# Router products turned round, layer 0's first three blocks made one, and layer 1's GpSimd sums taken two sequences ahead

### What is the reference?

```python
def _layernorm(x, axis=-1, eps=1e-05):
    m = jnp.mean(x, axis=axis, keepdims=True)
    v = jnp.var(x, axis=axis, keepdims=True)
    return (x - m) / jnp.sqrt(v + eps)
...
x = L0_attn_x
xn = _layernorm(x, axis=-1)
s = _L0_attn_ref(xn, ...)
g = _silu(_L0_ffn_ref(xn, ...))   # softmax(xn @ gate_w + gate_b), top 2 of 8 experts
x = x + s * g
xn = _layernorm(x, axis=-1)
s = _L1_attn_ref(xn, ...)
g = _silu(_L1_ffn_ref(xn, ...))   # argmax(xn @ wr + br), one of 8 experts
x = x + s * g
xn = _layernorm(x, axis=-1)
s = _L2_attn_ref(xn, ...)
g = _silu(_L2_ffn_ref(xn, ...))   # top 2 of xn @ gate_w.T + gate_b
x = x + s * g
... # layer 3 has no experts
```

### What does the change do?

Three things change. A router product had the tokens (128 columns of `xnT`) as stationary weights and streamed the 8 router columns past them. Now a copy of the router padded with zeros to 32 columns is stationary and 128 tokens stream past; the four tiles of a sequence write four groups of 32 partitions of one PSUM bank, ScalarE copies that out, and one transpose brings the logits back to tokens on partitions. Layer 0's load, norm and weight turns become `first_block`: statistics follow the loads, the root is taken in two halves, dense idle turns run on TensorE ahead of the work, eight loads move to ScalarE's queue, and the zeroing of `slots` to SyncE's. In layer 1, ScalarE's and GpSimd's first half of `g` runs two sequences ahead instead of one. The small blocks ahead of the norms of layers 1 and 2 go into those norms.

```diff
-def setup_block(k, loads):
-    nc = k.nc
+def first_block(k, gate_w, logits, xn, loads, turned, work):
+
+
+    nc, NB, E = k.nc, k.NB, EXPERTS
+    HALF, RING = NB // 2, 4
...
+        spread, router_wide = st.sb("spread", [P, 2, P]), st.sb("router_wide", [P, 32])
+        turn_ps, spread_ps, idle_ps, logit_ps = k.banks[0:2], k.banks[2:4], k.banks[4], k.banks[5:7]
+        w_ps = [k.banks[7], k.banks[4]]
...
+        late = len(loads) - 8
 
         @block.sync
         def _(sp):
             src = k.i["L0_attn_x"].rearrange("b (t p) d -> p (b t) d", p=P)
-            for b in range(k.NB):
+            for b in range(NB):
                 sp.dma_start(tiles(k.x, b), src[:, b * TPS:(b + 1) * TPS, :]).then_inc(k.x_in[b], 16)
-            fetch(k, sp, 0, loads)
+            fetch(k, sp, 0, loads[:late])
+            sp.wait_ge(zeroed, 1)
+            per = k.slots.shape[0] // P // SLOT_FILLS
+            for j in range(SLOT_FILLS):
+                dst = k.slots[j * per * P:(j + 1) * per * P, :].rearrange("(p n) d -> p n d", p=P)
+                zeros = k.g[:].rearrange("p t d -> p (t d)")[:, 0:per * ROW].rearrange("p (n d) -> p n d", d=ROW)
+                sp.dma_start(dst, zeros).then_inc(k.slots_zeroed, 16)
...
+            link(nc.gpsimd.memset(router_wide[:], 0.0))
+
+        @block.scalar
+        def _(act):
+            fetch(k, act, 0, loads[late:])
+            act.wait_ge(filled, 1)
+            for h in range(2):
+                act.wait_ge(collected, (h + 1) * HALF)
+                nc.scalar.activation(half(root, h), half(mv, h)[:, :, 1], ACT.Sqrt, bias=k.eps[:]).then_inc(rooted, 1)
+            for b in range(NB + 1):
+                if b < NB:
+                    act.wait_ge(flipped, b + 1)
+                    nc.scalar.copy(cols(k.xnT, b), turn_ps[b % 2][:]).then_inc(moved, 1)
+                if b == 1:
+                    ready(k, act, 0)
+                    act.wait_ge(filled, 10)
+                    nc.scalar.copy(router_wide[:, 0:E], gate_w[:]).then_inc(router_placed, 1)
+                if b >= 1:
+                    act.wait_ge(routed, b)
+                    if b >= 3:
+                        act.wait_ge(scored, b - 2)
+                    nc.scalar.copy(spread[:, (b - 1) % 2, :], spread_ps[(b - 1) % 2][:, 0:P]).then_inc(lifted, 1)
...
+            def measure(b):
+                dve.wait_ge(k.x_in[b], 16)
+                for t in range(TPS):
+                    ins = nc.vector.bn_stats(stat[:, b % RING, t, :], k.x[:, b * TPS + t, :])
+                ins.then_inc(measured, 1)
+
+            def collect(b):
+                dve.wait_ge(measured, b + 1)
+                for t in range(TPS):
+                    ins = nc.vector.bn_aggr(mv[:, b * TPS + t, :], stat[:, b % RING, t, :])
+                ins.then_inc(collected, 1)
+
+            def invert(h):
+                dve.wait_ge(rooted, h + 1)
+                dve.wait_ge(collected, (h + 1) * HALF)
+                inverse_root(nc, link, half(rstd, h), half(root, h), half(mv, h)[:, :, 1], half(newton, h))
+
+            def normalize(b):
+                for t in range(TPS):
+                    tile = b * TPS + t
+                    ins = nc.vector.tensor_scalar(xn[:, tile, :], k.x[:, tile, :], mv[:, tile, 0:1], rstd[:, tile:tile + 1],
+                                                  ALU.subtract, ALU.mult)
+                ins.then_inc(normed, 1)
+
+            link = Link(dve, chain)
             nc.vector.memset(k.g[:], 0.0).then_inc(zeroed, 1)
-
-        @block.scalar
-        def _(act):
-            act.wait_ge(zeroed, 1)
-            act.wait_ge(k.x_in[k.NB - 1], 16)
-            per = k.slots.shape[0] // P // SLOT_FILLS
-            for j in range(SLOT_FILLS):
-                dst = k.slots[j * per * P:(j + 1) * per * P, :].rearrange("(p n) d -> p n d", p=P)
-                src = k.g[:].rearrange("p t d -> p (t d)")[:, 0:per * ROW].rearrange("p (n d) -> p n d", d=ROW)
-                act.dma_start(dst, src).then_inc(k.slots_zeroed, 16)
+            for b in range(HALF):
+                measure(b)
+                if b >= 1:
+                    collect(b - 1)
+            measure(HALF)
+            collect(HALF - 1)
+            invert(0)
+            normalize(0)
+            normalize(1)
+            for b in range(HALF, NB - 1):
+                collect(b)
+                measure(b + 1)
+            collect(NB - 1)
+            normalize(2)
+            invert(1)
+            for b in range(3, NB):
+                normalize(b)
+            ready(k, dve, 0)
+            dve.wait_ge(filled, 6)
+            work(dve, Link(dve, worked))
+            for n, (dst, pieces) in enumerate(turned):
+                dve.wait_ge(w_flipped, n + 1)
+                nc.vector.tensor_copy(dst, w_ps[n][:, 0:len(pieces) * P]).then_inc(w_taken, 1)
...
+            for h in range(2):
+                dve.wait_ge(scored, (h + 1) * HALF)
+                nc.vector.tensor_copy(half(logits, h), logit_ps[h][:].rearrange("p (t e) -> p t e", e=32)[:, :, 0:E]).then_inc(read, 1)
+
+        @block.tensor
+        def _(pe):
+            def turn_rows(b):
+                pe.wait_ge(normed, b + 1)
+                if b >= 2:
+                    pe.wait_ge(moved, b - 1)
+                turn(nc, turn_ps[b % 2], [xn[:, b * TPS + t, :] for t in range(TPS)], k.ident).then_inc(flipped, 1)
+
+            def route(b):
+                if b == 0:
+                    pe.wait_ge(router_placed, 1)
+                pe.wait_ge(moved, b + 1)
+                if b >= 2:
+                    pe.wait_ge(lifted, b - 1)
+                for t in range(TPS):
+                    tile = b * TPS + t
+                    ins = nc.tensor.matmul(spread_ps[b % 2][t * 32:(t + 1) * 32, 0:P], router_wide[:],
+                                           k.xnT[:, tile * P:(tile + 1) * P], start=True, stop=True)
+                ins.then_inc(routed, 1)
+
+            def gather_logits(b):
+                pe.wait_ge(lifted, b + 1)
+                at = b % HALF * P
+                nc.tensor.transpose(logit_ps[b // HALF][:, at:at + P], spread[:, b % 2, :], k.ident[:]).then_inc(scored, 1)
+
+            def keep_busy(times):
+                for _ in range(times):
+                    turn(nc, idle_ps, [k.ident[:]] * TPS, k.ident)
+
+            pe.wait_ge(filled, 3)
+            for b in range(1, HALF + 1):
+                pe.wait_ge(collected, b)
+                keep_busy(3)
+            keep_busy(6)
+            for b in range(NB + 2):
+                if b < NB:
+                    turn_rows(b)
+                if b == 2:
+                    ready(k, pe, 0)
+                    for n, (dst, pieces) in enumerate(turned):
+                        turn(nc, w_ps[n], pieces, k.ident).then_inc(w_flipped, 1)
+                if 1 <= b <= NB:
+                    route(b - 1)
+                if b >= 2:
+                    gather_logits(b - 2)
 
 
...
-                if based:
-                    first_half(0)
-                for b in range(NB):
-                    if based and b + 1 < NB:
-                        first_half(b + 1)
-                    pool.wait_ge(scaled, b + 1)
...
+            if based:
+                first_half(0)
+                first_half(1)
+            for b in range(NB):
+                if based and b + 2 < NB:
+                    first_half(b + 2)
+                pool.wait_ge(scaled, b + 1)
+                if x_again:
+                    pool.wait_ge(k.x_in[b], 32)
+                nc.gpsimd.tensor_tensor(tiles(k.x, b), tiles(k.x, b), tiles(k.s, b), ALU.add).then_inc(added, 1)
...
+            if decay is not None:
+                ready(k, act, 1)
+                nc.scalar.activation(decay, decay, ACT.Sigmoid).then_inc(decayed, 1)
             if top == 2:
                 first_half(0)
+                if based:
+                    first_half(1)
             for b in range(NB):
-                if top == 2 and b + 1 < NB:
+                if based and b + 2 < NB:
+                    first_half(b + 2)
+                elif top == 2 and not based and b + 1 < NB:
                     first_half(b + 1)
...
+                if top == 2:
+                    act.wait_ge(summed, b + 1)
...
-            for b in range(NB):
-                act.wait_ge(turned, b + 1)
-                nc.scalar.copy(cols(k.xnT, b), turn_ps[b % 4][:]).then_inc(moved, 1)
+            for b in range(NB + 1):
+                if b < NB:
+                    act.wait_ge(turned, b + 1)
+                    nc.scalar.copy(cols(k.xnT, b), turn_ps[b % 3][:]).then_inc(moved, 1)
+                if E and b >= 1:
+                    act.wait_ge(routed, b)
+                    if b >= 3:
+                        act.wait_ge(scored, b - 2)
+                    nc.scalar.copy(spread[:, (b - 1) % 2, :], spread_ps[(b - 1) % 2][:, 0:P]).then_inc(lifted, 1)
...
+            if gate_n is not None:
+                dve.wait_ge(gate_turned, 1)
```

(150 more changed lines are left out.)

### Where does the old version spend its time?

The page is one execution under the profiler, slowest core; times in us unless marked ns, Lnnn a source line. Parts: engine busy times, 40 slices in busy tenths (PEclk is TensorE's granted clock), DMA queues, the critical chain, the costliest instruction groups (busy, mean ns, idle before and its releaser), DMA issues. The chain is left out here.

```text
span 2140.2 us, 45861 instructions
## 1 busy us (share of the span) xinstructions
PE 1834.4 (86%) x16582; PEld 1221.8 (57%) x16582; DVE 1348.0 (63%) x3964; ACT 1204.2 (56%) x2499; POOL 470.8 (22%) x552
## 2 busy tenths in 40 slices
PE   4487896558688999999999999999894489999988
PEld 3365896437665555555565555555783244445557
DVE  4777222643366777777777777775666567777625
ACT  1355455234437777777777777775234116666653
POOL 0263354363511212222200000000264200000000
PEclk9999998678889999999999999999897559999989
DMA  3410775146660000000000000020685224224001
GB/s 140 120 41 25 246 266 186 36 147 235 209 212 23 12 12 12 11 12 14 12 4 2 2 2 2 2 59 10 213 279 178 69 86 127 75 84 131 7 2 40
DMA packets 119966, 178.90 MB, mean 84 GB/s; under 512 B 16312, under 2 KB 76832, under 8 KB 119296
## 3 DMA queue, kind: packets, MB, share of 16 engines
q1 hardware_dynamic: 108400, 148.66, 21.7%
q0 software_dynamic: 10912, 22.53, 3.2%
q10 hardware_dynamic: 432, 4.79, 0.5%
HBM read 68.97 MB, written 45.72 MB: 54 GB/s over the span
## 5 line engine op out<-in xcount | busy, mean ns | idle before, releaser
L1945 ACT ACTIVATE t_p<-t_p,t_low 128x512 f32<-128x512 f32 x512 | 370.4, 723 | 198.6 <-DVE t_low L2011 198.4
L2011 DVE CUSTOM_DVE_ANT_0 t_p<-bank,L_skewed 128x512 f32<-128x512 f32 x512 | 333.1, 688 | 201.7 <-PE bank L1830 200.9
L2363 ACT ACTIVATE alibi_p<-pair 128x1024 f32<-128x1024 f32 (+1 forms) x192 | 168.1, 883 | 122.2 <-PE pair L2250 121.7
L1847 PEld LDWEIGHTS pair<-ident,t_p 64*128 64x128 f32 x4096 | 167.6, 139 | 79.0 <-issue 60.5
L2105 POOL COPY t_wide<-t_inverse 128x512 f32<-128x512 f32 x64 | 39.3, 614 | 706.7 <-DVE t_inverse L2027 706.7
L2422 DVE CUSTOM_DVE_ANT_0 alibi_junk<-bank,alibi_later 128x512 bf16<-128x512 f32 (+1 forms) x256 | 150.5, 622 | 63.9 <-PE bank L2262 61.1
L1847 PE MATMUL pair<-ident,t_p 64*128 64x64 f32 x4096 | 177.4, 224 | 1.6 <-ACT t_p L1945 0.3
L1830 PE MATMUL bank<-t_k_hi,t_q_hi 64*128 64x512 f32 x512 | 139.8, 538 | 3.5 <-DVE t_low L2011 3.5
L1797 PE MATMUL pair<-t_hT,L_wo 64*128 64x512 f32 x256 | 134.1, 604 | 0.9 <-DVE t_hT L2034 0.8
L2262 PE MATMUL bank<-alibi_k_aug,alibi_q_aug 32*128 32x512 f32 (+1 forms) x256 | 102.3, 519 | 33.3 <-DMA alibi_k_aug<-aug_k 15.5
L1793 PE MATMUL bank<-L_wv,xnT 64*128 64x512 f32 x240 | 125.5, 603 | 0.0
(11 more groups left out here) (564 smaller groups left out, 4571.4 us busy)
## 6 DMA issues: line engine op xcount, KB each, us to landing
L0moe_w<-L_packed SPq DMA_DIRECT2D x43, 578.0 KB
L2moe_w<-L_skewed SPq DMA_DIRECT2D x43, 450.0 KB, 3.1
L1moe_w<-L_packed SPq DMA_DIRECT2D x27, 578.0 KB, 3.5
alibi_q_aug<-aug_q SPq DMA_DIRECT2D x8, 1024.0 KB, 7.6
alibi_k_aug<-aug_k SPq DMA_DIRECT2D x8, 1024.0 KB, 7.8
L_skewed<-bias_table SPq DMA_DIRECT2D x16, 448.0 KB, 9.9
slots<-g ACTq DMA_DIRECT2D x3, 1560.0 KB, 10.2
L1norm_rows<-answers SPq DMA_DIRECT2D x8, 512.0 KB, 4.2
```

The lines of the kernel that those rows point to most:

```text
L1847: ins = nc.tensor.transpose(turn_ps[r][:, at:at + HALF], p[rows[r], u % RING, j * P:(j + 1) * P], k.ident[rows[r], rows[r]])
L1945: nc.scalar.activation(p[:, u % RING, :], p[:, u % RING, :], ACT.Exp, bias=low[:, u % 16:u % 16 + 1], scale=-1.0, accum_out=sums[:, n % 2, ...
L2011: nc.vector.tensor_tensor_reduce(out=p[:, u % RING, :], in0=score_ps[h][:], in1=skewed[:, (n % PAIRS) * 2 + h, start:start + SEQ], scale=- ...
L2363: nc.scalar.activation(p[:, u % P_RING, :, 0:w], flip_ps[u % 2][:, :, 0:w], ACT.Exp).then_inc(expd, 1)
```

### How fast was the old version?

| | |
|---|---|
| time, median of 3 runs | 2145.12 us (2143.41 to 2146.64) |
| the profiled execution | 2141.94 us, its span 2140.2 us |
| busy share | TensorE 86%, VectorE 63%, ScalarE 56%, GpSimd 22% |
| TensorE busy, 0 to 18.9 us, 18.9 to 51.2 us, 51.2 to 55.4 us | 0 us, 20.16 us, 1.30 us |
| granted clock in layer 1's norm, 361.5 to 388 us, to 408.2 us, to 422.1 us | 0.50, 0.71, 0.81 |

### What was expected?

The prediction took order and waiting, not any engine's total, to set the time where the change acts. Gains of 22 + 8.5 + 2.6 + 2, about 35 us, gave 2110 us, range 2102 to 2121 us.

### What happened to the run time?

The kernel now needs 1.2% less time.

The changed kernel takes 2123.25 us (median of four runs, 2118.83 to 2124.66), and the kernel before took 2145.88 us beside it. The ratio is 0.9882, with a 95% interval of 0.9846 to 0.9917. The forecast was 2110 us in 2102 to 2121. The kernel is faster, by 22.6 us where 35 were forecast, and the median lies 2.25 us above the range.

A forecast was written before the change was run, and what follows sets the result against it.

The forecast's parts named there:

- The sum: Layer 0, merged block: the route starts at 33 us in place of 55.5, 22 us gained.
- the early end of the range given: Layer 0, TensorE: the 72 idle transposes were to end near 19 to 24 us.
- the turns, router products and gathers: Layer 0, eight sequences: 8 to 11 us at TensorE's fast pace, partly behind VectorE.
- The account of TensorE: Layer 0: 72 idle transposes take some 17 us if TensorE stays slow, about 11 us once it runs fast.
- Layer 1's loop: Two ahead, VectorE's wait for GpSimd goes; period falls from 4.31 to about 2.9 us, six periods give 8.5 us.
- VectorE's four pieces: Layer 1's loop: VectorE's work of 1.05, 0.61, 0.78 and 0.31 us, said to leave a period of about 2.9 us.
- The small blocks: Ahead of the norms of layers 1 and 2: the two small blocks give 2.6 us.
- The router products in layers 1 and 2: Both norms: new router products give 2 us, less the added copy and transpose.
- The reason given: Layer 1's last router products ran slow, 0.21 us each; streaming 128 columns should keep TensorE fast.

### Why was the prediction right on the side and 13 us too hopeful?

**Main cause.** The time fell because layer 0's first three blocks became one. With the three old blocks put back and all else as changed, the kernel took 1.0006 times the time of before (0.9978 to 1.0034), against 0.9882 for the whole change, and layer 0's route started at 55.8 us again. Of the 21.6 us that the change gained there (55.5 to 33.9), 6.0 belong to the new form of the router products (with the old form in the merged block the route started at 39.9 us) and 15.6 to the order of work: statistics start at 5.1 us, with the loads, instead of 18.9.

**Layer 0.** The prediction put the route at 33 us, and it came at 33.9. The sum was right, in part by luck: the idle turns ended at 19.9 us, the early end of the range given, and the turns, router products and gathers behind them took 13.3 us, not 8 to 11. The account of TensorE was wrong: it took the idle turns as a price paid for the fast pace. With them taken out the route started at 33.7 us, since the router's copy holds TensorE until 22 us in any case. That copy waits in ScalarE's list behind the root of the second half.

**Layer 1's loop.** The prediction added up VectorE's four pieces at the durations they had with no GpSimd sum beside the multiply-adds, got a period of 2.9 us (its pieces add up to 2.75), and counted 8.5 us. This is the first step that failed. The period is 3.81 us, because the sum that no longer makes VectorE wait now runs at the same time as its multiply-adds, and four of those take 2.22 us instead of 1.14. With the first half of `g` only one sequence ahead again they took 1.14 us, and the way from the first scaling to the root 37.05 us against 33.8: the gain is 3.2 us. The kernel before had shown the cost: its first eight multiply-adds, with a sum beside them, took 3.20 us. The Trainium skill says on its page "SBUF — State Buffer", under "Who interferes with whom", that a VectorE instruction with two SBUF inputs contends with a GpSimd instruction that reads SBUF. The trace agrees, and here it is VectorE that pays: 1.1 us more for its four, while the sum goes from 1.26 to 1.31 us.

**The small blocks.** 2.6 us were counted for taking out the two small blocks, and the gaps they left did shrink by that: from layer 0's last expert product to the first scaling 11.3 us became 9.5, and from the last issue of layer 1's answers to the first load of `g` 4.1 us became 3.3. But the turn ahead of layer 2 was moved, not only removed: its copy went to the head of VectorE's list, where it waits for GpSimd to clear the padded tile. This is the second step that failed, as the moved work was not priced at all. Layer 2's norm took 29.2 us from first gate to root, 21.7 before. With the clearing put first in GpSimd's list it took 22.0 us, and the stretch from the first load of `g` to the route fell from 57.6 to 50.2 us.

**The router products in layers 1 and 2.** Here the term was too small: 2 us were counted, and from root to route layer 1 gained 3.65 us and layer 2 1.0 us. In layer 2 the logits came 3.2 us sooner, but the block ends with fills and stores of bias rows behind ScalarE's copies, and these came only 1.0 us sooner. The reason given, that streaming 128 columns keeps TensorE fast, is half of it: in a run with the old form, 8 streamed columns, in all three norms the granted clock fell to 0.50 in layers 0 and 1, though TensorE stayed busy (14.12 of 14.90 us in layer 0). In layer 2 of that run it stayed at 1.00, so the 8 columns alone do not decide it. The other half was missed. Four tiles that go to four groups of 32 partitions are multiplied at the same time: eight passes take 0.42 us, and 1.06 us when all are sent to the same 32 partitions. The page "TensorE: Matmul & The Clock Gate" of the Trainium skill advises, under "Why this matters for your kernels", to put small outputs at different multiples of 32 PSUM partitions so that they use distinct column groups. The trace agrees, at 2.5 times.

**What is left.** Read from the traces, the terms come to 24.5 us where 35 were counted: 21.6 in layer 0, 3.2 in the loop, 2.6 in the gaps, 4.6 from root to route, less 7.5 in layer 2's norm. The lead at layer 2's route was 22.8 us; at the end of the profiled execution it was 17.3. 4.1 us of that loss went in layer 3's attention, which the change does not touch (see the last section).

### What carries over to other kernels?

When a wait between two engines is removed, price their instructions as they run side by side, not as they ran in turn: here more than half of what the longer look-ahead was to give went that way (3.2 us came of 8.5). An instruction that moves to the head of an engine's list brings along what it waits for, so look up where its producer stands in the other engine's list (here 7.3 us behind the block's start). A product with few output rows is cheap if its tiles go to different 32-partition groups of PSUM: eight passes took 0.42 us instead of 1.06. And see what ends a block before counting a gain inside it: of 3.2 us at layer 2's logits, 1.0 us reached the next block.

### What did the runs show of the hardware?

Layer 3's attention, the same instructions in each kernel, took 311 to 330 us from run to run, as the granted clock (1.00 is 2.4 GHz, 0.50 is 1.2) fell late in it or not. Rows of windows of the kernel before, and of the changed kernel with layer 1's first half of `g` one sequence ahead again. The columns are the stretch in us, its length, busy us and instructions of TensorE, its weight loads, VectorE, ScalarE and GpSimd, then the granted clock, DMA share and GB/s:

```profile
2020.70:2040.70 20.00, 18.29 (x313) 9.85 (x310) 2.89 (x10) 15.01 (x21) 0.00 (x0) 1.00 0.03 9
2040.70:2060.70 20.00, 20.00 (x330) 11.54 (x330) 2.88 (x9) 15.60 (x20) 0.00 (x0) 1.00 0.01 2
```

```profile
2002.80:2022.80 20.00, 18.52 (x285) 9.57 (x282) 2.58 (x8) 13.38 (x18) 0.00 (x0) 0.83 0.03 9
2022.80:2042.80 20.00, 20.00 (x184) 10.05 (x180) 2.20 (x8) 8.45 (x11) 0.00 (x0) 0.50 0.01 2
```

TensorE was busy for all of the second 20 us in both, yet got through 330 instructions in one and 184 in the other. From the first product of p and v to the cut of the gate's weights the two took 313.6 and 330.0 us. The changed kernel's profiled run lost 4.1 us there (317.7 us). What lets the clock fall in one execution and not in another was not tried. It is why the single parts of the change are read here from stretches of the trace and not from whole times.
